# A first chunk loaded, normed and turned ahead of the weights' split, and GpSimd's start-up passes in another order

### What does this kernel compute?

```python
xn = _layernorm(x)                               # x: 4 x 4096 x 512
proj = einsum('bsd,kd->bsk', xn, W_in)           # z, x, B, C, dt, A, trap, angles
Bm, Cm = rot(_rms(B_raw, Bn_w) + B_bias), rot(_rms(C_raw, Cn_w) + C_bias)
h = a_t * h + x_t[..., None] * gb_t              # a scan over 4096 steps
y = einsum('bhpn,bhn->bhp', h, c_t) + D * x_t
out = x + (y * silu(z)) @ W_out.T + ffn(xn)
```

### What was edited?

The first chunk, `pc` and a part of the constants are loaded ahead of the weights, and the biases `rot_raw`, now kept in the tile `ld` and not in `arena`, behind them. VectorE does statistics and the Newton step of the first chunk ahead of the weights' maxima and its norm ahead of the split; the split is made in two halves around that of the chunk. GpSimd's pass over `rot_raw` goes ahead of those over `mh`, and those over `wo` and `wf` come last. ScalarE's rounding of the biases goes ahead of the cosine, and TensorE waits for `wo` and `mh` only at its last projection there. As `rot_raw` lies in `ld`, the first spreads of the decays into `ld` wait for `rot_done`.

```diff
 @block.sync
+            sp.dma_start(xn[:, :, :], u_chunk[0]).then_inc(u_in.sem, 16)
+            sp.dma_start(pc[:, :], pcols).then_inc(early_in, 16)
+            sp.dma_start(cst[:, :], consts[:, 0:N_KEEP]).then_inc(early_in, 16)
             for k in range(KD):
                 sp.dma_start(stage[k], w_in_k[k]).then_inc(stage_in[k], 16)
-            sp.dma_start(cst[:, :], consts[:, 0:N_KEEP]).then_inc(loaded, 16)
             sp.dma_start(bshare[:, 0:N_CONST - N_KEEP], consts[:, N_KEEP:]).then_inc(loaded, 16)
-            sp.dma_start(pc[:, :], pcols).then_inc(loaded, 16)
+            (the seven transfers into rot_raw)
...
                 if not outs:
-                    load_u(1)
-                    sp.wait_ge(lo_done, KD)
-                    (the seven transfers into rot_raw)
                     scratch(it)
+                    sp.wait_ge(rot_done, 1)
+                    sp.sem_inc(sp_step, 1)
                     first_spreads(it)
 @block.gpsimd
+            nc.gpsimd.memset(state[:, :, :, :], 0.0).then_inc(st_zero, 1)
             nc.gpsimd.partition_all_reduce(scales[:, 9:10], ...).then_inc(allmax_done, 1)
-            nc.gpsimd.memset(state[:, :, :, :], 0.0).then_inc(st_zero, 1)
             pool.wait_ge(loaded, 16 * n_loads)
+            pool.wait_ge(rot_in, 16 * 7)
+            pool.wait_ge(lo_done, KD)
+            nc.gpsimd.tensor_tensor(by_head, by_head, const("rmask", ...), ALU.mult).then_inc(rot_masked, 1)
             nc.gpsimd.tensor_tensor(mh, mh, const("mmask", ...), ALU.mult).then_inc(mh_done, 1)
             nc.gpsimd.tensor_tensor(mh, mh, const("mone", ...), ALU.add).then_inc(mh_done, 1)
+            pool.wait_ge(rot_max, 2)
+            nc.gpsimd.partition_all_reduce(scales[:, 17:18], ...).then_inc(rot_allmax, 1)
             pool.wait_ge(wo_hi_done, 2)
             nc.gpsimd.tensor_tensor(wo_r, wo, wo_hi, ALU.subtract).then_inc(wo_lo_done, 1)
 @block.scalar
                 if not outs:
+                    act.wait_ge(early_in, 32)
                     norm(n)
+                    act.wait_ge(scale_done, 4)
+                    round_weights(range(2))
                     for k in range(KD):
                         high_half(n, k)
+                    round_weights(range(2, KD))
+                    act.wait_ge(loaded, 16 * n_loads)
+                    (wo_hi and wf_hi rounded)
 ...
                 nc.scalar.activation(av, av, ACT.Ln).then_inc(lna_ok.sem, 1)
+                if not outs:
+                    act.wait_ge(rot_scaled, 3)
+                    nc.scalar.activation(rot_of, by_pair(rot_raw), ACT.Copy, scale=bias_up[0:NR]).then_inc(rot_rounded, 1)
 ...
                 x_out(n, 0)
-                (the same rounding of rot_raw)
 @block.vector
                 if not outs:
                     statistics(n, range(NB))
                     refine(n)
+                    (maxima of the weights, their scale)
                     norm(n, range(NB))
+                    split_weights(range(2))
                     for k in range(KD):
                         low_half(n, k)
-                    dve.wait_ge(mh_done, 2)
+                    split_weights(range(2, KD))
+                    dve.wait_ge(loaded, 16 * n_loads)
+                    (ones, sel_h, trig's last rows, wds_col)
 @block.tensor
                     pe.wait_ge(lo_done, KD)
-                    pe.wait_ge(wo_lo_done, 2)
-                    pe.wait_ge(mh_done, 2)
-                    pe.wait_ge(st_zero, 1)
+                    pe.wait_ge(ind_ready, 4)
 ...
                 rotate(n, 0, 1, 1)
+                if not outs:
+                    pe.wait_ge(loaded, 16 * n_loads)
+                    pe.wait_ge(wo_lo_done, 2)
+                    pe.wait_ge(mh_done, 2)
+                    pe.wait_ge(st_zero, 1)
                 project(gp1, DI).then_inc(z_mm.sem, 1)
```

### Where does the old version spend its time?

One profiled execution on the slowest core, in us unless ns is written; L12 is line 12 of the kernel. 1 busy time (PEld: TensorE's weight loads), 2 busy tenths in 40 slices (PEclk: granted clock), 3 DMA queues, 4 the chain that ended last, 5 costly groups with the idle time before them and its releaser, 6 DMA issues.

```text
span 4549.9 us, 145875 instructions
## 1 busy us (share of the span) xinstructions
PE 4358.6 (96%) x53952; PEld 2801.6 (62%) x53952; DVE 3853.4 (85%) x6716; ACT 3173.1 (70%) x7560; POOL 1977.1 (43%) x1676
## 2 busy tenths in 40 slices
PE   1899999999999999999999999999999999999999
PEld 0566666666666666666666666666666666666666
DVE  6888888888888888888888888888888888888886
ACT  3677777677776777776777777777767777767775
POOL 3444344444445444444444454443444344444444
PEclk9999999999999999999999999999999999999999
DMA  4333323333223333223333233332233322333322
GB/s 114 96 120 101 101 69 101 123 113 100 84 80 115 120 108 100 70 94 123 119 100 96 74 103 123 109 100 79 87 119 120 104 99 68 101 123 113 100 87 75
DMA packets 364085, 458.32 MB, mean 101 GB/s; under 512 B 15267, under 2 KB 277667, under 8 KB 362915
## 3 DMA queue, kind: packets, MB, share of 16 engines
q1 hardware_dynamic: 363622, 450.86, 30.8%
HBM read 413.05 MB, written 37.75 MB: 99 GB/s over the span
## 4 chain that ended last, share of the span: by engine, by line
PE 64%; DVE 14%; issue 8%; DMA 7%; SPq 4%; ACT 2%; DVEq 1%; ACTq 0%; POOL 0%
PE bank L1087 21%; DMA xn<-in_u_dram 7%; PE bank L1117 6%; PE four L1258 5%; PE four L1251 5%; PE four L1250 5%; PE bank L1237 5%; PE four L1136 3%; PE four L1180 3%; DVE ld L846 2%; DVE arena L830 2%; PE four L1145 2%; PE bank L1162 2%; ACT ld L545 2%; PE bank L1152 2%
## 5 line engine op out<-in xcount | busy, mean ns | idle before, releaser
L545 ACT ACTIVATE ld<-ld,gw 128x128 f32<-128x128 f32 x3072 | 935.8, 389 | 52.3 <-POOL ld L472 50.7
L1087 PE MATMUL bank<-x_hi,w_hi 128*128 128x512 f16 x2304 | 876.9, 381 | 7.8 <-DVE yc L1027 5.3
L1087 PE MATMUL bank<-x_lo,w_hi 128*128 128x512 f16 x2304 | 875.1, 380 | 0.0
L1087 PE MATMUL bank<-x_hi,w_lo 128*128 128x512 f16 x2304 | 875.1, 380 | 0.0
L487 POOL TENSOR_TENSOR state<-state,dec 128x256 f32<-128x256 f32 x256 | 161.7, 632 | 1094.2 <-PE four L1145 1084.7
L472 POOL TENSOR_SCALAR_AFFINE_SELECT ld<-ld 128x1024 f32<-128x1024 f32 x384 | 430.1, 1128 | 446.3 <-DMA ld<-cum_all 446.3
L846 DVE TENSOR_TENSOR ld<-bank,ld 128x512 f32<-128x512 f32 x768 | 492.9, 683 | 109.4 <-PE bank L1117 109.3
L560 ACT ACTIVATE sig<-bank,scales 128x512 f32<-128x512 f32 x256 | 175.9, 687 | 573.1 <-PE bank L1087 572.8
L1117 PE MATMUL bank<-arena 64*64 64x128 f32 x16384 | 565.6, 275 | 3.0
L1117 PEld LDWEIGHTS bank<-arena 64*64 64x64 f32 x16384 | 442.5, 132 | 101.0 <-issue 73.1
L494 POOL TENSOR_TENSOR res<-res,bout_bc 128x512 f32<-128x512 f32 x128 | 174.7, 1365 | 750.7 <-DMA res<-in_u_dram 750.7
(11 more groups left out here) (169 smaller groups left out, 8772.0 us busy)
## 6 DMA issues: line engine op xcount, KB each, us to landing
ld<-cum_all SPq DMA_DIRECT2D x384, 512.0 KB, 4.7
ecum<-ecum_all SPq DMA_DIRECT2D x256, 256.0 KB
arena<-cum_all SPq DMA_DIRECT2D x128, 512.0 KB, 6.7
xn<-in_u_dram SPq DMA_DIRECT2D x32, 1024.0 KB, 10.4
res<-in_u_dram SPq DMA_DIRECT2D x128, 256.0 KB, 5.5
out_dram<-res SPq DMA_DIRECT2D x128, 256.0 KB, 2.1
arena<-in_w_in_dram SPq DMA_DIRECT2D x4, 1216.0 KB, 9.0
wo<-in_w_out_dram SPq DMA_DIRECT2D x1, 2048.0 KB
```

What stands on the lines that cost most here:

```text
L545: e = nc.scalar.activation(v, v, ACT.Exp, bias=gw[:, 2 * i + b, h:h + 1])
L1087: m = mm(bank[:, :], w[:, k, c0:c0 + P], x[:, k, :], start=(k == 0 and i == 0), stop=(k == KD - 1 and i == 2))
```

### How long did it take before?

| what | us |
|---|---|
| median of 3 runs | 4549.38 (4548.07 to 4550.45) |
| profiled execution | 4551.73 |
| its span | 4549.9 |
| PE busy | 4358.6 (96%) |
| DVE busy | 3853.4 (85%) |
| ACT busy | 3173.1 (70%) |
| POOL busy | 1977.1 (43%) |

### What was predicted before the run?

TensorE bounds the kernel in its loop, and the change acts only on the start. Over 20 us gained at the first projection, mostly given back, sum to near zero, taken as 3 us: 4546 us, range 4533 to 4556.

### Faster or slower?

About level: a run takes 0.15% less time than it did.

| | before | after |
|---|---|---|
| median of 22 runs, us | 4547.69 | 4540.52 |
| lowest to highest, us | 4540.78 to 4551.69 | 4537.19 to 4544.09 |
| profiled execution, us | 4551.73 | 4542.28 |
| its span, us | 4549.9 | 4540.4 |

The ratio is 0.9985, with a 95% interval of 0.9978 to 0.9992: 7 us faster, by the interval 4 to 10 us.

The account below looks back on a forecast made before the run.

Parts of the forecast that it names:

- The loads bound the start: Before the first projection: waiting for all remaining loads, in at about 58 us, replaces the old chain; projection near 59, over 20 earlier.
- the terms given for it (45.7, 12 and 2.5 us): Start: loads were in at 45.7 us; bias transfers of about 12 us and the chunk's 2.5 us now stand ahead.
- The first chunk's late landing and the two held-up normalisation steps: Start: chunk landing at 53.6 us and VectorE steps of 6.7 and 8.7 us, held by GpSimd passes, leave the chain.
- The angle steps wait for GpSimd's passes, one for each pass: VectorE's start: steps wait behind passes of 8.8, 4.8, 4.5 us; after a 4.43 us reduction, bias scale near 83, not 93.4.
- The 8.81 us weight pass then holds up VectorE's next two steps: Start, after the bias scale: GpSimd's weight pass delays two VectorE steps until about 93 us, against 95.5 before.
- ScalarE's rounding and the later decay spreads: Start: 3.7 us rounding ahead of cosine and sine, and spreads waiting for the bias tile, give back 2 to 3 us.
- The sum is near zero, taken as 3 us: Whole start: the early projection's gain is mostly given back; some 8 us gained if VectorE slips past some passes.

### Why was the prediction right in direction, and what it missed?

**The main cause of the 7 us.** The kernel before had, in the loop's first chunk, a standstill of GpSimd of 7.9 us: behind its last reduction over the partitions GpSimd had to switch back to ordinary two-input passes, and the first of these was the pass over the state in the loop. ScalarE and TensorE waited for it. The change put the passes over `wo` and `wf` behind that reduction, so the switch (7.2 us) came ahead of the loop, and the third gate of the first chunk gained 6.9 us over the first gate. With GpSimd's old order put back and all of the early load kept, the kernel took 4551.56 us against 4549.34 before; with only a one-column reduction added behind those passes, so that the switch was back in the loop, 4550.86 against 4548.38. Either alone takes the whole gain away. The eight traces agree: from the first to the third gate of the first chunk it takes 23.1 to 24.5 us in the four kernels where the switch lies ahead of the loop, and 29.1 to 30.3 us in the four where it lies in it. Not settled is how much of the 7 us the switch is by itself: put ahead of the loop in the kernel before, by a one-column pass and nothing else, it gave 4546.09 us against 4548.38, less than 7 us and within the noise. The Trainium skill (GPSIMD Engine Reference, section 2.1 Instruction dispatch) says that the first call to a freshly loaded GpSimd kernel also pays a load of code of about 6 us. The trace agrees in size, with standstills of 6.8 to 7.9 us ahead of the ordinary pass; that such a load fills them no run here shows.

**The loads bound the start: all in at about 58 us, first projection near 59.** Right: 59.0 and 60.2 us, though the terms given for it (45.7, 12 and 2.5 us) add up to 60.2 and not 58. The first chunk's late landing and the two held-up normalisation steps are gone, as forecast. The bias transfers moved ahead of the weights `wo` and `wf` took the place of the late chunk, and the first projection still came 21.3 us earlier.

**The angle steps wait for GpSimd's passes, one for each pass; bias scale near 83 us.** Right: three steps took 12.3 us and ended with the three passes; the scale came at 84.6. With the passes cut to 64 columns the three took 1.5 us. The Trainium skill (SBUF — State Buffer, section Who interferes with whom) says that a VectorE instruction with two inputs in SBUF, or in a two-port mode, and a GpSimd instruction that reads SBUF exclude each other, and that the second is fully blocked. The trace agrees: each of the three ended within 0.6 us of the end of a pass, and took 2.8 to 4.9 us in place of 0.4 to 0.7. Whether the first two, which have one input each, ran in such a mode, no run here shows.

**The 8.81 us weight pass then holds up VectorE's next two steps until about 93 us.** Wrong in place, near in size. The pass did not follow the reduction at once: the switch of 7.2 us, which the prediction did not know, lay between. The two steps ran free, and the pass met the scans instead, which took 10.56 us and not 1.35.

**ScalarE's rounding and the later decay spreads give back 2 to 3 us.** Half hidden: ScalarE's part lay under the held-up scans. With the passes cut it came out, as a wait of 2.91 us. What the spreads alone cost was not tried.

**The sum is near zero, taken as 3 us.** For the start that was near: the first scores came 2.3 us earlier in the trace. Without the moved switch the runs show no gain at all; an early start worth some 2 us is too small for them to tell. The failed step is the bound of the sum: it treated the start as all that the change touches. The order of GpSimd's passes also decides where its switch falls, and that term of 7 us in the loop was left out. It was to be read in the trace before, as a gap of 7.9 us that waits for nothing, at 141 us in the chain. The range of 4533 to 4556 us held 4540.5 since the omitted term is small beside it; that the term helped and did not hurt was luck.

### What carries over to other kernels?

Behind a GpSimd reduction over the partitions, let an ordinary two-input pass follow where GpSimd has time, ahead of a loop and not in it; look for "issue" gaps of several us on GpSimd and for the configuration rows of its queue. Before loading something earlier, ask which engine's long passes then lie beside the steps that it sets free: VectorE's small steps cost whole passes of GpSimd here, wherever the passes were put.

### What did the runs show of the hardware that was not expected?

A tile of two columns, declared in the middle of the others, moved the tiles behind it by 8 bytes and cost 25 us: the kernel before with the one-column pass took 4571.09 us with it and 4546.09 without it. The waits of VectorE show where, with that tile and then without it (us in total, times, longest):

```profile
DVE stats L786 <- DMA xn<-in_u_dram: 113.9, 32, 7.1
```

```profile
DVE stats L785 <- DMA xn<-in_u_dram: 89.0, 32, 5.9
```

The chunk's transfer takes 11.1 us from issue to landing in place of 10.3, and VectorE waits 24.9 us longer for it over the 32 chunks. The chunk's own tile `xn` is declared ahead of the new one, so a move of its own is not the cause. Which of the moved tiles slows the transfers was not tried.

The masks of the decays (affine_select) stand on GpSimd between the reduction and the switch with no configuration row ahead of them, and took 1.1 us each but for one of 2.9 us in the kernel before: not every instruction of GpSimd sets off the switch.
